# Mixing products of one path from two row groups, with a second copy of weights and activations

### What is the reference?

```python
delta = jnp.pad(x[:, :-1], ((0, 0), (1, 0), (0, 0))) - x
z = jnp.tanh((x + delta * mu_x) @ Wx1).reshape(Bn, Ln, 5, RLO)      # RLO = 32
mus = jnp.einsum('blnr,nrd->blnd', z, Wx2)                          # K = 32, d = 512
mr, mw, mk, mv, mg = (mus[:, :, i] for i in range(5))
r = (x + delta * mr) @ Wr
w = jnp.tanh((x + delta * mw) @ Ww1) @ Ww2 + bw
k = (x + delta * mk) @ Wk
v = (x + delta * mv) @ Wv
g = (x + delta * mg) @ Wg
```

### What was edited?

The rows of `wx2` that were unused in its second half get second copies of the weights of v, r and g, at row groups 32, 64 and 96; no tensor grows. ScalarE writes tanh of v twice, to `zx` rows 96 and 32, and later copies z of r and g within `zx` to their second row group (`f_again`, behind `k_quantized`). `mus` is split: `mus_pair` is the old alternation of w and k; `mus_split` takes one path, with j = 0 from the first row group and j = 1 from the second, issued alternately, after both banks are free. w, k wait for the tanh of k, v for both of its own, r and g for their copies. The number of products is unchanged.

```diff
+PATH_AGAIN = {"v": 1, "r": 2, "g": 3}
...
-            def mus(n, *paths):
-                if "w" in paths:
-                    pe.wait_ge(s["ztanh"], n + 1)
-                elif "v" in paths:
-                    pe.wait_ge(*read_out("front", n, "z"))
+            def mixing(job, path, row, slot, j, a):
+                return mm(job.bank[:, C * a:C * a + C], wx2[row:row + RLO, slot, (2 * j + a) * P:(2 * j + a) * P + P],
+                          zx[row:row + RLO, PATH_N[path], :], start=True, stop=True, tile_position=(row, 0))
+
+            def mus_pair(n, *paths):
+                pe.wait_ge(s["ztanh"], 2 * n + 1)
                 for j in range(2):
                     jobs = [use("front", n, "mu", path, j) for path in paths]
...
                     for a in range(2):
                         for path, job in zip(paths, jobs):
-                            k = PATH_N[path]
-                            r = RLO * (k % 4)
-                            last = mm(job.bank[:, C * a:C * a + C],
-                                      wx2[r:r + RLO, k // 4, (2 * j + a) * P:(2 * j + a) * P + P], zx[r:r + RLO, k, :],
-                                      start=True, stop=True, tile_position=(r, 0))
+                            last = mixing(job, path, RLO * PATH_N[path], 0, j, a)
                             if a == 1:
                                 last.then_inc(job.full, 1)
+
+            def mus_split(n, path):
+                if path == "v":
+                    pe.wait_ge(s["ztanh"], 2 * n + 2)
+                else:
+                    pe.wait_ge(s["zagain"], 2 * n + "rg".index(path) + 1)
+                places = [(RLO * (PATH_N[path] % 4), PATH_N[path] // 4), (RLO * PATH_AGAIN[path], 1)]
+                jobs = [use("front", n, "mu", path, j) for j in range(2)]
+                for job in jobs:
+                    if job.again:
+                        pe.wait_ge(job.freed, job.before)
+                for a in range(2):
+                    for j, job in enumerate(jobs):
+                        last = mixing(job, path, *places[j], j, a)
+                        if a == 1:
+                            last.then_inc(job.full, 1)
...
-                    mus(p, "w", "k")
+                    mus_pair(p, "w", "k")
...
-                    mus(p, "v")
+                    mus_split(p, "v")
...
-                    mus(p, "r")
+                    mus_split(p, "r")
...
-                    mus(p, "g")
+                    mus_split(p, "g")
...
             def f_tanh(n):
                 job = use("front", n, "z")
                 act.wait_ge(job.full, job.before + 1)
-                ps, free = job.bank, job.freed
                 for path in PATHS:
                     k = PATH_N[path]
                     r = RLO * (k % 4)
-                    ins = f(zx[r:r + RLO, k, :], ps[r:r + RLO, C * (k // 4):C * (k // 4) + C], ACT.Tanh)
-                    if path == "k":
+                    z = job.bank[r:r + RLO, C * (k // 4):C * (k // 4) + C]
+                    ins = f(zx[r:r + RLO, k, :], z, ACT.Tanh)
+                    if path == "v":
+                        r = RLO * PATH_AGAIN[path]
+                        ins = f(zx[r:r + RLO, k, :], z, ACT.Tanh)
+                    if path in "kv":
                         ins.then_inc(s["ztanh"], 1)
-                ins.then_inc(free, 1)
+                ins.then_inc(job.freed, 1)
+
+            def f_again(n):
+                act.wait_ge(*read_out("front", n, "z"))
+                for path in "rg":
+                    k = PATH_N[path]
+                    r, again = RLO * (k % 4), RLO * PATH_AGAIN[path]
+                    f(zx[again:again + RLO, k, :], zx[r:r + RLO, k, :], ACT.Copy).then_inc(s["zagain"], 1)
...
                     f_tanh(p)
                 if back:
                     k_quantized(k)
+                if ahead:
+                    f_again(p)
                 if back:
                     k_silu(k, 0, range(0, 2))
...
+    for path, r in PATH_AGAIN.items():
+        pack[RLO * r:RLO * r + RLO, lo + D:lo + 2 * D] = A["Wx2"][PATH_N[path]]
```

More of the change, by code:

```diff
@@ L331, in decoder_layer @@
                  "stats_f", "aggr_f", "std_f", "rstd_f", "nmr_f", "xn_f", "stats_b", "aggr_b", "std_b", "rstd_b", "nmr_b", "xn_b",
-                 "ztanh", "edge", "kept", "delta_done", "xz_done", "mixed", "mixed_k", "gtanh", "rkb_done", "vrep_in0", "vrep_in1", "vrep_in2", "vrep_in3",
+                 "ztanh", "zagain", "edge", "kept", "delta_done", "xz_done", "mixed", "mixed_k", "gtanh", "rkb_done", "vrep_in0", "vrep_in1", "vrep_in2", "vrep_in3",
                  "kv_ready", "s0_set", "scanned", "rs_ready", "carried",
```

### What did one profiled run look like?

The page is one execution under the profiler, slowest core; times in us unless marked ns, Lnnn a source line. Parts: engine busy times, 40 slices in busy tenths (PEclk is TensorE's granted clock), DMA queues, the critical chain, the costliest instruction groups (busy, mean ns, idle before and its releaser), DMA issues.

```text
span 1139.2 us, 15420 instructions
## 1 busy us (share of the span) xinstructions
PE 1039.7 (91%) x5078; PEld 623.5 (55%) x5078; DVE 875.1 (77%) x1503; ACT 572.3 (50%) x1262; POOL 313.8 (28%) x212
## 2 busy tenths in 40 slices
PE   6968988598999999899999999999999999989786
PEld 4536546444675456635674467446754567335554
DVE  3339866997889878787798778978898788856694
ACT  3351457435564546354645555455645464457454
POOL 0005322443214420442136121631144204401000
PEclk9989998889999999999999999999999999999898
DMA  8976887352007210432036201620062105322001
GB/s 326 397 282 173 243 295 311 94 140 75 19 20 171 75 70 19 112 113 93 1 70 172 92 2 44 177 95 19 20 172 74 51 19 124 100 74 75 1 1 38
DMA packets 64147, 126.64 MB, mean 111 GB/s; under 512 B 6336, under 2 KB 39360, under 8 KB 60096
## 3 DMA queue, kind: packets, MB, share of 16 engines
q1 hardware_dynamic: 62048, 110.92, 31.9%
q10 hardware_dynamic: 2016, 14.68, 3.8%
HBM read 71.05 MB, written 20.97 MB: 81 GB/s over the span
## 4 chain that ended last, share of the span: by engine, by line
PE 63%; DVE 16%; ACT 7%; issue 6%; DMA 5%; POOL 2%; SPq 1%; DVEq 0%; ACTq 0%; POOLq 0%
PE bank L499 33%; PE bank L807 5%; PE bank L761 4%; PE bank L622 4%; PE bank L840 4%; DVE work L1639 3%; DMA work<-in_ffn 2%; PE bank L682 2%; PE bank L513 2%; PE bank L798 2%; POOL work L2055 1%; DVE work L1768 1%; DVE work L1769 1%; DVE work L1559 1%; PE bank L829 1%
## 5 line engine op out<-in xcount | busy, mean ns | idle before, releaser
L499 PE MATMUL bank<-work,wp 128*128 128x256 f32 (+2 forms) x960 | 222.4, 386 | 4.6 <-DVE work L1559 2.6
L499 PEld LDWEIGHTS bank<-work,wp 128*128 128x128 f32 (+2 forms) x960 | 171.8, 183 | 47.8 <-issue 16.4
L2032 POOL TENSOR_TENSOR work<-work 128x512 f32<-128x512 f32 x64 | 70.5, 1122 | 387.1 <-DVE work L1586 387.1
L2041 POOL TENSOR_TENSOR work<-work 128x1024 f32<-128x1024 f32 x60 | 142.4, 2375 | 99.7 <-DMA work<-work 99.7
L1639 DVE TENSOR_TENSOR_SCAN work<-bank,work 128x256 f32<-128x256 f32 x240 | 161.2, 733 | 9.7 <-POOL work L2041 3.9
L761 PE MATMUL bank<-gv,work 128*128 128x512 f32 x256 | 119.5, 604 | 2.3 <-ACT work L1196 2.1
L499 PE MATMUL bank<-wf,work 128*128 128x512 bf16 x512 | 116.7, 380 | 4.8 <-DVE work L1752 2.2
L499 PE MATMUL bank<-gv,work 128*128 128x512 f32 x256 | 117.2, 602 | 0.2
L1184 ACT ACTIVATE work<-bank,st 128x64 f32<-128x64 f32 x256 | 76.2, 323 | 70.3 <-DVE st L1702 69.9
L499 PEld LDWEIGHTS bank<-wf,work 128*128 128x128 bf16 x512 | 47.8, 98 | 68.5 <-DVE work L1752 5.8
L807 PE MATMUL bank<-wp,work 128*128 128x128 f32 x512 | 71.1, 288 | 12.8 <-ACT work L1229 12.8
(11 more groups left out here) (164 smaller groups left out, 1616.5 us busy)
## 6 DMA issues: line engine op xcount, KB each, us to landing
work<-work SPq DMA_DIRECT2D x240, 128.0 KB, 2.4
gv<-g_scratch SPq DMA_DIRECT2D x16, 1024.0 KB, 5.8
gv<-v_scratch ACTq DMA_DIRECT2D x14, 1024.0 KB, 5.1
wf<-in_pairs SPq DMA_DIRECT2D x7, 1792.0 KB, 8.4
v_scratch<-wf SPq DMA_DIRECT2D x64, 128.0 KB, 6.7
g_scratch<-gv SPq DMA_DIRECT2D x8, 1024.0 KB, 8.5
xin<-in_x SPq DMA_DIRECT2D x8, 512.0 KB, 3.9
work<-in_ffn SPq DMA_DIRECT2D x1, 4096.0 KB, 27.3
```

The lines of the kernel that those rows point to most:

```text
L499: last = mm(dst, l, r, start=(n == 0), stop=(n == len(pairs_) - 1), **kw)
L2032: g.tensor_tensor(a, a, xT[:, 2 * j:2 * j + 2, 1:C + 1], ALU.add).then_inc(s["mixed"], 1)
L2041: g.tensor_tensor(kv, kv, kT[:, m, :].unsqueeze(1).to_broadcast([P, 4, C]), ALU.mult).then_inc(s["kv_ready"], 1)
```

### How long did it take before?

| what | value |
|---|---|
| median of 3 runs | 1141.09 us (1140.85 to 1142.51) |
| profiled execution, own time / span | 1141.01 us / 1139.2 us |
| TensorE busy (PE) | 1039.7 us, 91% |
| VectorE busy (DVE) | 875.1 us, 77% |
| ScalarE busy (ACT) | 572.3 us, 50% |
| GpSimd busy (POOL) | 313.8 us, 28% |
| mixing products L622, PE | 65.8 us, 320 passes |
| share of the chain of waits | PE 63%, DVE 16%, ACT 7% |

### What was expected?

TensorE was taken to bound the six turns; 2.9 us less per chunk gave 17.3 us at most, cut by VectorE waits to about 2.0 us per turn, 12 us in all: 1129 us, range 1121 to 1138 us.

### What happened to the run time?

Run time stayed within half a per cent, down by 0.48%.

| | before | after |
|---|---|---|
| median | 1141.99 us (1140.85 to 1144.28, 7 runs) | 1137.93 us (1136.79 to 1139.24, 7 runs) |
| ratio | | 0.9952, 95% interval 0.9935 to 0.9969 |
| profiled execution, span | 1139.2 us | 1137.4 us |
| TensorE busy | 1039.7 us | 1028.0 us |
| ScalarE busy | 572.3 us | 581.5 us |

The kernel is faster, by 0.5% and not by the forecast 1.1%. TensorE is busy 11.7 us less and the median falls by 4.1 us. (The trace after lacks 30 of TensorE's 5078 passes, so a part of the 11.7 us is missing records.)

A forecast was written before the change was run, and what follows sets the result against it.

The forecast's parts named there:

- The two row groups overlap: Blocks of v, r and g: each should drop from 1.92 to about 0.96 us, 2.9 us of TensorE per chunk.
- v's saving is kept: Mixing block of v in each of six turns: its saving, from 1.92 to about 0.96 us, kept for the most part.
- r's saving is kept for the most part: Mixing block of r in each of six turns: most of its saving, from 1.92 to about 0.96 us, stays.
- g's loss: Behind the g block: about half of g's saving lost in TensorE's waits for VectorE.
- VectorE's busy share in the stretch behind g: VectorE busy 15.66 of 17.00 us behind the g block, then 14.13 of 17.00 us; expected to give some saving back.
- The wait of 2.98 us ahead of the transposes: Before the next turn's transposes: TensorE already waits 2.98 us for a bank VectorE frees last, so g's saving partly goes.
- ScalarE's three new operations: 0.37 us each, ahead of the first Silu: counted as nothing; the rival has them delay the Silu chain, giving 1148.9 us.
- Six turns: Turns mixing one chunk beside another's feed-forward: 17.3 us saved at most, about 2.0 us per turn, 12 us in all, expected.

### Why the prediction of 1129 us was wrong

**The main cause.** The change takes 0.86 us off TensorE in each of three places of a turn, the stretch of 120.33 us that mixes one chunk while other chunks pass through the later stages. Only the first, the products of path v, makes the turn shorter by that much; r gives 0.12 us and g 0.25 us, so a turn falls to 119.10 us. With v's block alone changed the turn took 119.46 us, with r and g alone 119.96 us. Behind r and behind g TensorE comes to transposes that need VectorE's fourth butterfly step (the butterflies are VectorE's adds and subtracts of the Hadamard transform). VectorE starts its row of steps before the shortened block, so the row ends no sooner for it. Before the change the step was ready only 0.13 us early behind r and 0.30 us early behind g; in the changed kernel TensorE waits 0.57 and 0.40 us for it.

**The two row groups overlap, as forecast.** Eight passes of v took 1.06 us instead of 1.92, where 0.96 had been worked out as half of the 1.93 us that the w and k products, already issued alternately, need for 16 passes. The Trainium skill says that products with few rows run at the same time if they lie in distinct row groups ("TensorE: Matmul & The Clock Gate", Part 3: Packing small matmuls); the trace agrees, with these 1.06 us beside 1.92. The saving of a block was put at 0.96 us and measured 0.86 to 0.87: a small part of the miss.

**v's saving is kept, as forecast.** Behind v TensorE goes on with the projection of w and the feed-forward products, and the other engines had been waiting for these: VectorE, which may write the blend of v only when the projection of w has read the same buffer, waited 1.93 us for it before and 1.07 us after. It gained what TensorE gained, and the turn lost nothing of the 0.86 us.

**The step that failed: that r's saving is kept for the most part.** It was read off the chain of waits, where r's block and the projection of v followed each other without a gap. The chain shows only who came last, not how close the next one was. VectorE's fourth butterfly step and TensorE's transposes behind r, in the kernel before:

```profile
673.34 0.68 DVE L1769 TENSOR_TENSOR work<-work 128x512 f32<-128x512 f32 x1
674.28 1.04 PE L798 MATMUL bank<-wp,work 128*128 128x128 f32 x8
```

and in the changed one:

```profile
673.07 0.69 DVE L1795 TENSOR_TENSOR work<-work 128x512 f32<-128x512 f32 x1
673.89 1.09 PE L812 MATMUL bank<-wp,work 128*128 128x128 f32 x8 [0.57 <-DVE work L1795]
```

Where TensorE waits for this step, it starts 0.13 us after its end (673.07 + 0.69 = 673.76 us). In the kernel before it could have started so at 674.15 us and started at 674.28 us: 0.13 us of slack, and r's saving was 0.12 us. The copy that the first Hadamard product needs follows the start of the transposes by 0.69 us in both kernels (674.97 and 674.58 us). ScalarE is a close second. Its row in the kernel before:

```profile
672.83 1.52 ACT L1086 ACTIVATE work<-xs,st 128x512 f32<-128x512 f32 x2 [0.43 <-DVE st L1544]
674.48 0.60 ACT L1123 ACTIVATE work<-bank 128x512 f32<-128x512 f32 x1
674.97 1.08 ACT L1229 ACTIVATE work<-bank 128x512 f32<-128x512 f32 x2
```

Its copy of v (674.48 us) came right behind TensorE there; in the changed kernel it starts at 673.98 us, right at the end of the normalizing operations (674.08 us), and only 0.23 us sooner after the start of r's block. So with every butterfly step halved, when VectorE is out of the way, r gave 0.26 us and no more; with 1.5 us of normalizing moved out of ScalarE's row as well, r brought 0.65 of 0.86 us.

**g's loss was forecast too small.** It was put at half; 0.61 of 0.86 us are lost. Behind g the down projection runs, and then the second Hadamard block waits for the same VectorE step. Before, it ended at 696.63 + 0.69 = 697.32 us, so TensorE's transposes could have started at 697.44 us and started at 697.74 us: 0.30 us of slack. In the changed kernel they wait for it, and start 0.12 us after its end:

```profile
697.05 1.09 PE L812 MATMUL bank<-wp,work 128*128 128x128 f32 x8 [0.40 <-DVE work L1795]
```

With every butterfly step halved, g brought the whole 0.86 us, and the kernel before, with the same halving, kept its turn of 120.33 us. VectorE's busy share in the stretch behind g, 92% before, was a hint, but it doesn't say when the step ends that TensorE needs.

**The wait of 2.98 us ahead of the transposes was misread.** TensorE stood idle for 2.98 us from 475.26 us on in the kernel before. The prediction took that for a bank that VectorE frees late, and for a wait of every turn. It stands in one turn only; at that moment VectorE sits idle too, for a reason that the profile doesn't show. In the kernel before:

```profile
478.06 0.16 DVE L1631 TENSOR_REDUCE work<-carry 128x4 f32<-128x4 f32 x1 [2.58 <-issue]
...
478.23 1.09 PE L725 MATMUL bank<-wp,work 128*128 128x128 f32 x8 [2.98 <-issue]
```

After the change the same hole (2.86 us) comes in the middle of a group of eight passes, between the seventh and the eighth, so it is not a wait for a bank.

**ScalarE's three new operations cost nothing that a turn shows.** They take 1.2 us per chunk. v's saving of 0.86 us arrives whole with its extra tanh in place, and behind r and g VectorE ends last and not ScalarE.

**Six turns of 1.23 us make 7.4 us; the medians differ by 4.1 us**, and the ratio's interval stands for a saving of 3.5 to 7.4 us. In the two profiled executions the saving was 1.8 us. The five turns between the first and the sixth w, k block brought 4.7 us (604.65 to 599.96 us), not five times 1.23 us: the turn with the hole took 123.59 us before and 123.85 us after. From 477 to 483 us the granted clock was 1.00 before; after, it was 0.73 in the first half of this stretch and 0.70 in the second, and eight passes behind the hole took 1.97 us instead of 1.09. The folding and quantizing stages ahead of the turns took 2.76 us longer, and the part behind them 0.1 us longer, although it begins with one more changed turn. The stages ahead move by themselves: the kernel before and its version with halved butterflies run the same program up to the first butterfly, well behind the w, k block at 287 us, yet reached that block at 287.46 and 290.74 us. Over all traces the unchanged mixing (three kernels) reaches it between 286.7 and 290.7 us and the whole change (three kernels) between 287.2 and 290.2 us. So the 2.76 us can't be put down to the change. Two places show what moves there. First, near 147.6 us, eight passes take 1.09 us before and 1.97 us after:

```profile
145.50:151.50 6.00, 2.23 (x22) 1.44 (x24) 4.76 (x9) 3.29 (x6) 0.06 (x1) 1.00 1.05 390
```

```profile
145.50:151.50 6.00, 3.54 (x20) 2.26 (x22) 4.45 (x9) 3.61 (x6) 0.37 (x1) 0.65 1.01 372
```

The first row is the kernel before, at a granted clock of 1.00 (2.4 GHz); the second is the changed one, at 0.65 on average, as it is granted 1.2 GHz for most of the stretch; the clock was still 1.00 while TensorE waited 2.29 us for VectorE (to 146.90 us) and fell just behind this wait; the kernel before has the wait too, with 1.89 us and no fall. The other place is a clash of VectorE with GpSimd. The kernel before, VectorE and GpSimd:

```profile
214.35 2.06 DVE L1493 TENSOR_SCALAR work<-work 128x2176 f32<-128x2176 f32 x1 [2.27 <-ACT work L1070]
...
217.65 1.22 DVE L1493 TENSOR_SCALAR work<-work 128x2048 f32<-128x2048 f32 x1
```

```profile
212.89 2.37 POOL L2041 TENSOR_TENSOR work<-work 128x1024 f32<-128x1024 f32 x1 [2.36 <-DMA work<-work]
```

and the changed one:

```profile
215.73 1.29 DVE L1519 TENSOR_SCALAR work<-work 128x2176 f32<-128x2176 f32 x1 [2.27 <-ACT work L1084]
...
218.27 3.39 DVE L1519 TENSOR_SCALAR work<-work 128x2048 f32<-128x2048 f32 x1
```

```profile
217.25 3.33 POOL L2067 TENSOR_TENSOR work<-work 128x1024 f32<-128x1024 f32 x1 [5.33 <-DMA work<-work]
```

The same two VectorE operations take 3.28 us together before and 4.68 us after, depending on when GpSimd's product falls beside them. The slow one ends 1.1 us behind GpSimd's (221.66 against 220.58 us), about its own length without the clash. The Trainium skill has the rule ("SBUF — State Buffer", Who interferes with whom): VectorE in a mode that uses both ports, and GpSimd, hold the shared ports for a whole instruction, and the second to issue waits. The trace agrees: in both kernels the operation that is slow issued second, and this VectorE operation needs 1.22 us for 2048 columns, while a butterfly step, with two inputs, needs as much for 1024. Whether the change costs anything in these stages on the mean was not separated. The mean granted clock of the changed kernel's runs is a little lower, 0.962 against 0.967, though in the steady turns both are granted 1.00, apart from the stretch behind the hole. If the mean is made up of the two levels, that is about 11 us more at 1.2 GHz, and by the eight passes that took 1.97 instead of 1.09 us it would cost up to 5 us (an estimate), enough for the missing 3.3 us. That the change lowers the clock, or that this is where they went, is not shown.

### What carries over to other kernels?

A block on the chain of waits is worth shortening only by the slack of the engine that comes second. Before counting a saving, list the instructions of each other engine that TensorE meets again behind the block, and take the time by which they are ready before TensorE needs them: here VectorE's step was 0.13 us early behind r and 0.30 us behind g, and 0.12 and 0.25 us of 0.86 were gained. Do it for the third engine too: with VectorE's steps halved, ScalarE let r gain only 0.26 us. A block whose result the other engines themselves are waiting for passes its whole saving on, as v's did, and it brought 70% of the gain with one extra operation per chunk; r and g needed two copies and brought the rest.

### What did the runs show of the hardware that was not expected?

- An operation of VectorE on 128 x 2048 fp32 took 1.22 us or 3.39 us, with a GpSimd operation of 2.4 or 3.3 us near it, clear of it or overlapping, and which of two operations was hit changed from kernel to kernel.
- In both kernels TensorE and VectorE stop together near 478 us (TensorE for 2.98 and 2.86 us), once in the run, while no row names a releaser. The cause stays open.
- The kernel before and its version with halved butterflies run the same program up to the w, k block near 287 us, and reached it 3.3 us apart (287.46 and 290.74 us), while their steady turns, apart from the one with the hole, then agree within 0.01 us. Differences of a few microseconds are better read from the turns than from single times.
